# T of a pair made one step ahead of its products, with fewer transposes on TensorE and another order of VectorE's sums and TL

## The chip, the cores and the metric

The kernel runs on one core of a Trainium2 chip. The metric is the time of one execution on the device, in microseconds (us). The profile is of one execution, whose own time stands beside the span that its records cover.

## The reference

`x` is 8 matrices of 512 x 512 in fp32, `T` is 100 such matrices, and `itok` is 8 integers that each choose one matrix of `T`.

```python
def reference(x, itok, T):
    Tb = T[itok - 1]
    return x + jnp.einsum('bij,bjk->bik', Tb, x)
```

## The kernel before

**Tiling.** A unit is one block of 128 output rows of one of the 8 batches, so there are 32 units, four to a batch, and unit U belongs to batch U // 4. Two units are a pair, and the main loop goes over 16 pairs; its step k multiplies units 2k and 2k+1. A product of one unit has a depth of 512, which is 4 matmuls of 128x512. Batch b uses slot b % 3 of `T_sb` and b % 4 of `x_sb`.

**Splitting fp32 into parts.** For accuracy every unit is three products. T and x are each cut into a high part (`TH_r`, `xH`), a low part (`TL`, `xL`) and a combination of the two (`TD_r`, `xD`). TensorE makes `same` = TH x xH + TL x xL (`multiply_high`, `multiply_low`), ScalarE seeds the bank `diff` with a multiple of `same` (`seed`), TensorE adds TD x xD to it (`multiply_diff`), and VectorE forms x - diff in `out_sb` (`sum_up`).

**Making T ready.** A product needs the block of T transposed. Seven units (0 to 3 of batch 0, 4 to 6 of batch 1) are transposed by TensorE against `eye`; the others by VectorE in 32x32 blocks, for which the blocks must already lie exchanged in SBUF. So each of those units is loaded by four DMAs of 64 KB (pieces=G in `T_transfers`), where a unit that TensorE turns is a part of one large DMA. Both kinds write the PSUM tile `turned`, which holds one pair. Then follow ScalarE (`TH_r`, from `turned`), VectorE (`TL`, from `TH_r` and `turned`) and GpSimd (`TD_r`, from `TH_r` and `TL`). `turned` may be overwritten for the next pair when `TL` is made.

**Making x ready**, by halves of a batch, h = 0 to 15: ScalarE makes `xH`, GpSimd `xL`, ScalarE copies `xH` to the PSUM tile `xH_copy`, and VectorE makes `xD`.

**What sets the order.** Each engine executes its own list in the order in which it is written, and semaphores hold it where it needs another's result. `single_units`, `T_pairs`, `x_halves` and `xD_halves` say what is made in which step. In step k >= 2 the kernel makes T of pair k+2, and pairs 2 and 3 are both made in step 1. All DMAs of T and nearly all stores are issued by SyncE's queue, one batch of T after the other, and the stores of batch b come behind T of batch b+3 in that list. `out_sb` has two slots: `sum_up` of the first unit of batch b >= 2 waits on `stored` of the slot, that is, until both stores of batch b-2 have landed.

Of the kernel before, what the change touches and what calls it, by code (L numbers as in the profile page):

```python
# [5 lines left out]
def cond_resid(nc, x, itok, T, out):  # L6
# [11 lines left out]
    B, D, _ = x.shape  # L18
    K = T.shape[0]
    P = 128  # L20
    N = D // P
# [4 lines left out]
    X_SLOTS, T_SLOTS, X_SETS, T_SETS, OUT_SLOTS = 4, 3, 3, 4, 2  # L26
    RADIX = 4096.0
    LEAN = 1.0 - 0.5 / RADIX
    BY_PE = [N, N - 1] + [0] * (B - 2)
    FIRST_X = [(0, 1), (1, 2), (2, 4)]  # L30
    WARM, REWARM = 7, 3
    HALVES = [slice(0, D // 2), slice(D // 2, D)]
# [9 lines left out]
    with ctx:  # L42
# [46 lines left out]

        def single_units(k):
            return [2, 3] if k == 0 else []

        def T_pairs(k):
            return [p for p in {0: [], 1: [2, 3]}.get(k, [k + 2]) if p < PAIRS]

        def x_halves(k):
            return [h for h in [k + 2] if h < 2 * B]

        def xD_halves(k):
            return [h for h in [k + 1] if 2 <= h < 2 * B]

        def by_pe(U):
            return U % N < BY_PE[U // N]

        def turns_by_pe(U):
            return sum(by_pe(V) for V in range(U))
# [10 lines left out]
        def T_transfers(b):  # L119

            if b == 0:
                return {0: (1, 1), 1: (2, 1), 2: (N, 1)}
            pe = BY_PE[b]
            return {n: (min(n + 2, pe), 1) for n in range(0, pe, 2)} | {n: (n + 1, G) for n in range(pe, N)}

        def wait_T_loaded(eng, U):
            b, n = U // N, U % N
# [9 lines left out]
        def load_x(eng, b, tiles=slice(0, N)):  # L137
            eng.dma_start(x_sb[b % X_SLOTS][:, tiles], x_part[b, :, tiles]).then_inc(x_loaded[b % X_SLOTS], 16)

        def load_T(eng, t, b):  # L140
            s = b % T_SLOTS
            for n, (end, pieces) in T_transfers(b).items():
                if pieces == 1:
                    eng.dma_start(T_sb[s][:, n:end], T_rows[bass.ds(t, 1), :, n:end].rearrange("a p n j -> (a p) n j")  # L144
                                  ).then_inc(T_loaded[s][n], 16)
                    continue
                for g in range(G):
                    eng.dma_start(T_sb[s][g * Q:(g + 1) * Q, n].rearrange("q (m c) -> q m c", m=G),
                                  T_part[bass.ds(t, 1), n, g].rearrange("a q m c -> (a q) m c")
                                  ).then_inc(T_loaded[s][n], 16)  # L150
# [4 lines left out]
        @block.sync  # L155
        def _(sp):
            def matrix(entry):
                t = sp.value_load(entry) - 1  # L158
                t = t + (t < 0) * K
                t = t * (t > 0)  # L160
                t = t + (t > K - 1) * (K - 1 - t)
                return sp.snap(t, min_val=0, max_val=K - 1)

            t = matrix(itok_row[0:1, 0:1])
            load_T(sp, t, 0)
            load_x(sp, 1)
            sp.wait_ge(itok_loaded, 16)
            for b in range(1, T_SLOTS):
                load_T(sp, matrix(itok_sb[0:1, b:b + 1]), b)
            for b in range(B - 1):  # L170
                if b + T_SLOTS < B:
                    t = matrix(itok_sb[0:1, b + T_SLOTS:b + T_SLOTS + 1])
                    wait_turned(sp, (b + 1) * N)
                    load_T(sp, t, b + T_SLOTS)
                for n in (2, N):
                    sp.wait_ge(sum_ready, b * N + n)
                    store(sp, b, slice(n - 2, n), stored[b % OUT_SLOTS])
            sp.wait_ge(sum_ready, UNITS - 1)
            store(sp, B - 1, slice(N - 2, N - 1), last_stored)
            sp.wait_ge(sum_ready, UNITS + 1)  # L180
            store(sp, B - 1, slice(N - 1, N), last_stored, HALVES[1])
            sp.wait_ge(last_stored, 16 * 4)
            for s in range(OUT_SLOTS):
                sp.wait_ge(stored[s], 32 * ((B - 2 - s) // OUT_SLOTS + 1))

        @block.scalar
        def _(act):
# [50 lines left out]
            copy_xH_half(0)  # L238
            cut_T(1)
            copy_xH_half(1)  # L240
            for k in range(PAIRS):
                b = k // 2
                seed(2 * k)
                for U in single_units(k)[:1]:
                    cut_T(U)
                for h in x_halves(k):
                    cut_x_half(h)
                for p in T_pairs(k)[:1]:
                    cut_T_pair(p)
                if k % 2 == 0 and k and b + 2 < B:  # L250
                    if b >= 2:
                        act.wait_ge(sum_ready, (b - 1) * N)
                    load_x(act, b + 2)
                seed(2 * k + 1)
                for U in single_units(k)[1:]:
                    cut_T(U)
                for h in x_halves(k):
                    copy_xH_half(h)
                for p in T_pairs(k)[1:]:
                    cut_T_pair(p)  # L260
                if k == 0:
                    load_x(act, 2)
# [6 lines left out]
        def _(pool):  # L269
# [23 lines left out]

            cut_T(0)
            cut_T(1)
            for k in range(PAIRS):
                for U in single_units(k)[:1]:
                    cut_T(U)
                for h in x_halves(k):
                    cut_x_half(h)  # L300
                for U in single_units(k)[1:]:
                    cut_T(U)
                for p in T_pairs(k):
                    cut_T_pair(p)

        @block.vector
        def _(dve):
# [24 lines left out]
            def turn_pair(p):  # L332
                for U in (2 * p, 2 * p + 1):
                    if not by_pe(U):
                        turn(U)
# [23 lines left out]
            cut_x_half(0)  # L359
            cut_T(1)  # L360
            cut_x_half(1)
            for k in range(PAIRS):
                for p in T_pairs(k)[:1]:
                    turn_pair(p)
                for h in xD_halves(k):
                    cut_x_half(h)
                if k:
                    sum_up(2 * k - 1)
                for U in single_units(k):
                    cut_T(U)  # L370
                for p in T_pairs(k)[:1]:
                    cut_T_pair(p)
                for p in T_pairs(k)[1:]:
                    turn_pair(p)
                sum_up(2 * k)
                for p in T_pairs(k)[1:]:
                    cut_T_pair(p)
# [6 lines left out]
        def _(pe):  # L384
# [11 lines left out]
            def turn(U):  # L396
# [9 lines left out]
            def turn_pair(p):  # L406
                for U in (2 * p, 2 * p + 1):
                    if by_pe(U):
                        turn(U)

            def multiply_high(U):
                b, n = U // N, U % N
# [44 lines left out]
            warm_up()  # L457
            turn(0)
            rewarm(REWARM)
            for k in range(PAIRS):  # L460
                multiply_high(2 * k)
                if k == 0:
                    turn(1)
                multiply_low(2 * k)
                for U in single_units(k)[:1]:
                    turn(U)
                for p in T_pairs(k)[:1]:
                    if k != 2:
                        turn_pair(p)
                if k:  # L470
                    multiply_diff(2 * k - 1)
                if k == 2:

                    turn_pair(T_pairs(k)[0])
                multiply_high(2 * k + 1)
                multiply_low(2 * k + 1)
                for U in single_units(k)[1:]:
                    turn(U)
                multiply_diff(2 * k)
                for p in T_pairs(k)[1:]:  # L480
                    turn_pair(p)
            multiply_last_diff(UNITS - 1)


# [14 lines left out]
```

## Time and profile before

| | us |
|---|---|
| median of 3 timed runs | 107.69 (106.44 to 109.64) |
| profiled execution, its own time | 106.63 |
| profiled execution, span of its records | 104.8 |
| TensorE busy in the span (matmuls) | 98.3 |
| VectorE busy | 84.4 |
| GpSimd busy | 73.2 |
| ScalarE busy | 67.2 |

Busy time is the sum of an engine's instructions over the span. Matmuls are pipelined, so an instruction's own time (about 1.07 for the four of a product) is longer than the distance to the next product's start (0.91). The granted TensorE clock was 1.000 over the span.

### The profile page before, as it was taken

The numbers are of one execution on the slowest core, as the hardware profiler recorded it, in microseconds if no ns is written. First come the engines' busy times: TensorE is split into PE (matmuls) and PEld (weight loads), VectorE is DVE, ScalarE is ACT, GpSimd is POOL, SyncE is SP. The second block draws the span as 40 slices with busy tenths as digits, with TensorE's granted clock in tenths as the row PEclk, the third lists the DMA queues.
The fourth block names the chain that finished last, engine by engine and source line by source line (L and its number), as shares of the span: only waits on it lengthen the run. The fifth ranks groups of instructions, "written<-read, shape, count | busy, mean of one in ns | idle before, by whom it ended". The sixth has DMA issues, their size and how long they took to land.

```text
span 104.8 us, 1790 instructions
## 1 busy us (share of the span) xinstructions
PE 98.3 (94%) x452; PEld 82.0 (78%) x452; DVE 84.4 (80%) x96; ACT 67.2 (64%) x86; POOL 73.2 (70%) x38
## 2 busy tenths in 40 slices
PE   4989999999699999999999999999999999999960
PEld 4978888888488887888788888888888888888840
DVE  0174764987999999999999999999999999932250
ACT  0765796687368586877777777686868677711110
POOL 2001569996989797979798989989898969830000
PEclk9999999999999999999999999999999999999999
DMA  1999999996689968996899689987999440422064
GB/s 54 299 258 437 398 236 265 328 216 136 155 245 358 346 157 277 338 352 168 210 326 346 216 245 349 324 278 137 369 242 404 170 203 0 200 117 83 6 259 141
DMA packets 19164, 25.29 MB, mean 241 GB/s; under 512 B 2130, under 2 KB 15186, under 8 KB 18258
## 3 DMA queue, kind: packets, MB, share of 16 engines
q1 hardware_dynamic: 17568, 17.18, 55.1%
q10 hardware_dynamic: 1586, 8.00, 23.0%
q8 instruction: 4, 0.07, 0.3%
q14 instruction: 6, 0.05, 0.1%
HBM read 16.78 MB, written 8.39 MB: 240 GB/s over the span
## 4 chain that ended last, share of the span: by engine, by line
PE 81%; DMA 5%; DVE 5%; ACT 2%; issue 2%; SPq 2%; DVEq 0%
PE same L420 26%; PE same L431 26%; PE diff L442 25%; DMA T_sb<-T 5%; PE turned L403 3%; SPq L158 1%; DVE TL L345 1%; DVE xD L321 1%; DVE turned L328 1%; ACT TH_r L218 1%; ACT xH_copy L205 1%; DVE out_sb L380 1%; DVE out_sb L353 1%; PE same L394 1%; SPq L144 0%
## 5 line engine op out<-in xcount | busy, mean ns | idle before, releaser
L291 POOL TENSOR_TENSOR TD_r<-TH_r,TL 128x1024 fp32r<-128x1024 f32 x14 | 33.8, 2415 | 7.0 <-issue 6.1
L420 PE MATMUL same<-xH,TH_r 128*128 128x512 f32 x128 | 34.6, 392 | 0.0
L442 PE MATMUL diff<-xD,TD_r 128*128 128x512 f32 x124 | 33.7, 392 | 0.9 <-DVE xD L321 0.9
L278 POOL TENSOR_TENSOR xL<-x_sb,xH 128x1024 fp32r<-128x1024 f32 x14 | 33.7, 2409 | 0.9
L431 PE MATMUL same<-xL,TL 128*128 128x512 f32 x128 | 34.4, 390 | 0.0
L226 ACT ACTIVATE diff<-same 128x512 f32<-128x512 f32 x31 | 18.0, 582 | 20.3 <-PE same L431 13.0
L431 PEld LDWEIGHTS same<-xL,TL 128*128 128x128 f32 x128 | 24.0, 188 | 5.0
L420 PEld LDWEIGHTS same<-xH,TH_r 128*128 128x128 f32 x128 | 23.8, 188 | 5.1 <-ACT TH_r L211 0.2
L442 PEld LDWEIGHTS diff<-xD,TD_r 128*128 128x128 f32 x124 | 23.0, 188 | 6.1 <-DVE xD L321 1.3
L328 DVE STREAM_TRANSPOSE turned<-T_sb 128x512 f32<-128x512 f32 x25 | 26.4, 1105 | 0.2
L353 DVE TENSOR_TENSOR out_sb<-x_sb,diff 128x512 f32<-128x512 f32 x31 | 21.2, 684 | 6.1 <-PE diff L442 6.1
L321 DVE SCALAR_TENSOR_TENSOR xD<-xL,xH_copy 128x1024 fp32r<-128x1024 f32 x16 | 19.4, 1215 | 2.4 <-POOL xL L278 1.5
L345 DVE SCALAR_TENSOR_TENSOR TL<-TH_r,turned 128x1024 fp32r<-128x1024 f32 x14 | 17.1, 1220 | 0.7 <-ACT TH_r L218 0.7
L218 ACT ACTIVATE TH_r<-turned 128x1024 fp32r<-128x1024 f32 x14 | 14.4, 1027 | 4.4 <-POOL TD_r L291 2.7
L205 ACT ACTIVATE xH_copy<-xH 128x1024 f32<-128x1024 f32 x16 | 16.4, 1025 | 0.0
L199 ACT ACTIVATE xH<-x_sb 128x1024 fp32r<-128x1024 f32 x14 | 14.8, 1054 | 0.0
L283 POOL TENSOR_TENSOR TD_r<-TH_r,TL 128x512 fp32r<-128x512 f32 x4 | 5.2, 1296 | 10.8 <-DVE TL L339 10.8
L310 DVE TENSOR_TENSOR xL<-x_sb,xH 128x512 fp32r<-128x512 f32 x4 | 2.7, 690 | 5.6 <-ACT xH L190 5.5
L389 PE MATMUL diff<-eye 128*128 128x128 f32 x16 | 3.8, 431 | 1.5 <-POOL eye L272 1.5
L403 PEld LDWEIGHTS turned<-eye,T_sb 128*128 128x128 f32 x28 | 4.2, 206 | 1.1 <-DMA T_sb<-T 0.7
L403 PE MATMUL turned<-eye,T_sb 128*128 128x128 f32 x28 | 4.4, 285 | 0.5 <-DMA T_sb<-T 0.5
L389 PEld LDWEIGHTS diff<-eye 128*128 128x128 f32 x16 | 3.5, 330 | 1.5 <-POOL eye L272 1.5
(20 smaller groups left out, 20.1 us busy)
## 6 DMA issues: line engine op xcount, KB each, us to landing
out<-out_sb SPq DMA_DIRECT2D x14, 512.0 KB, 5.3
T_sb<-T SPq DMA_DIRECT2D x100, 64.0 KB, 4.1
x_sb<-x ACTq DMA_DIRECT2D x6, 1024.0 KB, 6.5
T_sb<-T SPq DMA_DIRECT2D x2, 512.0 KB, 7.5
x_sb<-x SPq DMA_DIRECT2D x1, 1024.0 KB, 8.5
T_sb<-T SPq DMA_DIRECT2D x3, 256.0 KB, 5.7
x_sb<-x ACTq DMA_DIRECT2D x2, 256.0 KB, 3.7
x_sb<-x ACTq DMA_DIRECT2D x1, 512.0 KB, 4.7
```

The lines of the kernel that those rows point to most:

```text
L205: nc.scalar.activation(xH_copy[:], half(xH, h).bitcast(fp32), COPY).then_inc(xH_copied, 2)
L218: nc.scalar.activation(TH_r[p % T_SETS][:], turned[:], COPY, scale=LEAN / RADIX).then_inc(TH_ready, 2)
L226: nc.scalar.activation(diff[U % 2][:], same[U % 2][:], COPY, scale=-(RADIX + 1.0)).then_inc(seeded, 1)
L278: nc.gpsimd.tensor_tensor(half(xL, h), x_sb[b % X_SLOTS][:, i:i + 2], half(xH, h).bitcast(fp32), ALU.subtract).then_inc(xL_ready, 2)
L291: nc.gpsimd.tensor_tensor(TD_r[s][:], TH_r[s][:].bitcast(fp32), TL[s][:].bitcast(fp32), ALU.subtract).then_inc(TD_ready, 2)
L321: nc.vector.scalar_tensor_tensor(half(xD, h), half(xL, h).bitcast(fp32), -RADIX, xH_copy[:], ALU.mult, ALU.add).then_inc(xD_ready, 2)
L328: nc.vector.transpose(turned[:, U % 2].rearrange("p u (m q) -> p m u q", q=Q), T_sb[b % T_SLOTS][:, n].rearrange("p (m c u) -> p m u c", c ...
L345: nc.vector.scalar_tensor_tensor(TL[s][:], TH_r[s][:].bitcast(fp32), -RADIX, turned[:], ALU.mult, ALU.add).then_inc(TL_ready, 2)
L353: nc.vector.tensor_tensor(out_sb[b % OUT_SLOTS][:, n], x_sb[b % X_SLOTS][:, n], diff[U % 2][:], ALU.subtract).then_inc(sum_ready, 1)
L420: nc.tensor.matmul(same[U % 2][:], TH_r[p][:, i, j], xH[s][:, j], start=(j == 0), stop=False)
L431: done = nc.tensor.matmul(same[U % 2][:], TL[p][:, i, j], xL[s][:, j], start=False, stop=(j == N - 1))
L442: done = nc.tensor.matmul(diff[U % 2][:], TD_r[p][:, i, j], xD[s][:, j], start=False, stop=(j == N - 1), skip_group_check=True)
```

## The change

T of pair k+1 is now made in step k, instead of T of pair k+2. TensorE turns units 0, 1 and 2 only; VectorE turns 3 to 31. VectorE makes TL of the new pair ahead of both `sum_up` calls of the step, where one of them stood ahead of it. Batch 0 of T comes in three groups: unit 0, units 1 and 2 in one DMA, and unit 3 in four pieces behind x of batch 1. Batch 1 of T comes in 16 pieces where it came in one DMA for two units, one for the third and four pieces for the last.

```diff
-    BY_PE = [N, N - 1] + [0] * (B - 2)
+    BY_PE = N - 1
...
         def T_pairs(k):
-            return [p for p in {0: [], 1: [2, 3]}.get(k, [k + 2]) if p < PAIRS]
+            return [p for p in [k + 1] if 2 <= p < PAIRS]
...
         def x_halves(k):
+            return [h for h in {0: [2, 3], 1: []}.get(k, [k + 2]) if h < 2 * B]
+
+        def copied_halves(k):
             return [h for h in [k + 2] if h < 2 * B]
...
             if b == 0:
-                return {0: (1, 1), 1: (2, 1), 2: (N, 1)}
-            pe = BY_PE[b]
-            return {n: (min(n + 2, pe), 1) for n in range(0, pe, 2)} | {n: (n + 1, G) for n in range(pe, N)}
+                return {0: (1, 1), 1: (3, 1), 3: (N, G)}
+            return {n: (n + 1, G) for n in range(N)}
...
             t = matrix(itok_row[0:1, 0:1])
-            load_T(sp, t, 0)
+            load_T(sp, t, 0, range(BY_PE))
             load_x(sp, 1)
+            load_T(sp, t, 0, range(BY_PE, N))
             sp.wait_ge(itok_loaded, 16)
...
+            seed(0)
+            cut_T(2)
+            cut_x_half(2)
+            cut_T(3)
+            seed(1)
+            copy_xH_half(2)
+            cut_x_half(3)
+            load_x(act, 2)
+            for k in range(1, PAIRS):
                 b = k // 2
                 seed(2 * k)
...
                 for h in x_halves(k):
                     cut_x_half(h)
-                for p in T_pairs(k)[:1]:
+                for p in T_pairs(k):
                     cut_T_pair(p)
...
+                for h in copied_halves(k):
+                    copy_xH_half(h)
                 seed(2 * k + 1)
...
+            turn(3)
+            cut_T(2)
+            cut_T(3)
+            sum_up(0)
+            for k in range(1, PAIRS):
+                for p in T_pairs(k):
+                    turn(2 * p)
+                    turn(2 * p + 1)
                 for h in xD_halves(k):
                     cut_x_half(h)
-                if k:
-                    sum_up(2 * k - 1)
-                for U in single_units(k):
-                    cut_T(U)
-                for p in T_pairs(k)[:1]:
+                for p in T_pairs(k):
                     cut_T_pair(p)
-                for p in T_pairs(k)[1:]:
-                    turn_pair(p)
+                sum_up(2 * k - 1)
                 sum_up(2 * k)
```

TensorE's list, from the first product on. Before (`same<-xH` is the high product, `same<-xL` the low one, `diff<-xD` the third, `turned<-eye` a unit's transposes):

```order
L420 MATMUL same<-xH,TH_r 128x512 x4
L403 MATMUL turned<-eye,T_sb 128x128 x4
L431 MATMUL same<-xL,TL 128x512 x4
L403 MATMUL turned<-eye,T_sb 128x128 x4
L420 MATMUL same<-xH,TH_r 128x512 x4
L431 MATMUL same<-xL,TL 128x512 x4
L403 MATMUL turned<-eye,T_sb 128x128 x4
L442 MATMUL diff<-xD,TD_r 128x512 x4
L420 MATMUL same<-xH,TH_r 128x512 x4
L431 MATMUL same<-xL,TL 128x512 x4
L403 MATMUL turned<-eye,T_sb 128x128 x8
```

The same stretch of TensorE's list after the change:

```order
L411 MATMUL same<-xH,TH_r 128x512 x4
L399 MATMUL turned<-eye,T_sb 128x128 x4
L422 MATMUL same<-xL,TL 128x512 x4
L399 MATMUL turned<-eye,T_sb 128x128 x4
L411 MATMUL same<-xH,TH_r 128x512 x4
L422 MATMUL same<-xL,TL 128x512 x4
L433 MATMUL diff<-xD,TD_r 128x512 x4
L411 MATMUL same<-xH,TH_r 128x512 x4
L422 MATMUL same<-xL,TL 128x512 x4
L433 MATMUL diff<-xD,TD_r 128x512 x4
```

The transposes of units 3 to 6 are gone from it: four behind the low product of unit 1, eight behind that of unit 2, and a last four further down the list before.

VectorE's list in two steps of the main loop, before (the step begins with the two transposes):

```order
L328 STREAM_TRANSPOSE turned<-T_sb 128x4x4x32 x2
L321 SCALAR_TENSOR_TENSOR xD<-xL,xH_copy 128x1024
L353 TENSOR_TENSOR out_sb<-x_sb,diff 128x512
L345 SCALAR_TENSOR_TENSOR TL<-TH_r,turned 128x1024
L353 TENSOR_TENSOR out_sb<-x_sb,diff 128x512
```

VectorE's list after the change, from its first transpose to the end of the second step:

```order
L331 STREAM_TRANSPOSE turned<-T_sb 128x4x4x32
L337 SCALAR_TENSOR_TENSOR TL<-TH_r,turned 128x512 x2
L351 TENSOR_TENSOR out_sb<-x_sb,diff 128x512
L331 STREAM_TRANSPOSE turned<-T_sb 128x4x4x32 x2
L324 SCALAR_TENSOR_TENSOR xD<-xL,xH_copy 128x1024
L343 SCALAR_TENSOR_TENSOR TL<-TH_r,turned 128x1024
L351 TENSOR_TENSOR out_sb<-x_sb,diff 128x512 x2
```

Between the transposes and TL there were xD and one sum; now there is xD alone, and both sums follow TL.

SyncE's queue, from its first DMA to the first pieces of batch 1 of T, before (128x1024 is two units, 32x4x128 one piece):

```order
L144 DMA T_sb<-T 128x512
L144 ISA
L144 DMA T_sb<-T 128x512
L144 ISA
L144 DMA T_sb<-T 128x1024
L138 DMA x_sb<-x 128x2048
L158 TENSOR_LOAD itok_sb
L144 ISA x2
L144 DMA T_sb<-T 128x1024
L144 ISA
L144 DMA T_sb<-T 128x512
```

SyncE's queue after the change, up to the first piece of batch 1:

```order
L146 DMA T_sb<-T 128x512
L146 ISA
L146 DMA T_sb<-T 128x1024
L138 DMA x_sb<-x 128x2048
L150 ISA
L150 DMA T_sb<-T 32x4x128
L150 ISA
L150 DMA T_sb<-T 32x4x128
L150 ISA
L150 DMA T_sb<-T 32x4x128
```

x of batch 1 moved up by one DMA, and unit 3 became four pieces behind it. Up to the first store the queue issued 3 + 6 + 16 + 16 = 41 DMAs of T, and now 2 + 4 + 16 + 16 + 16 = 54.

## Rows read from the trace of the kernel before

**Rows 1.** The page, busy time of each engine, share of the span.

```profile
PE 98.3 (94%) x452; PEld 82.0 (78%) x452; DVE 84.4 (80%) x96; ACT 67.2 (64%) x86; POOL 73.2 (70%) x38
```

**Rows 2.** Chain that ended last: start us, us, what.

```profile
14.35 0.47 PE turned L403 x4
...
17.59 0.96 PE turned L403 x8
```

**Rows 3.** TensorE in order of time: start, us, engine, line, operation, idle before.

```profile
28.63 0.73 PE L442 MATMUL diff<-xD,TD_r 128*128 128x512 f32 x2 [0.91 <-DVE xD L321]
...
96.43 1.07 PE L442 MATMUL diff<-xD,TD_r 128*128 128x512 f32 x4
```

**Rows 4.** Busy PE, PEld, DVE, ACT, POOL in a stretch, then clock, DMA share, GB/s.

```profile
60.00:80.00 20.00, 20.00 (x90) 16.54 (x89) 20.00 (x24) 14.85 (x19) 17.55 (x9) 1.00 0.95 285
```

**Rows 5.** One step of the main loop in order of time, VectorE and ScalarE.

```profile
47.14 2.10 DVE L328 STREAM_TRANSPOSE turned<-T_sb 128x512 f32<-128x512 f32 x2
49.13 1.21 DVE L321 SCALAR_TENSOR_TENSOR xD<-xL,xH_copy 128x1024 fp32r<-128x1024 f32 x1
49.40 1.03 ACT L218 ACTIVATE TH_r<-turned 128x1024 fp32r<-128x1024 f32 x1 [0.28 <-POOL TD_r L291]
50.26 0.68 DVE L353 TENSOR_TENSOR out_sb<-x_sb,diff 128x512 f32<-128x512 f32 x1
50.85 1.22 DVE L345 SCALAR_TENSOR_TENSOR TL<-TH_r,turned 128x1024 fp32r<-128x1024 f32 x1
51.03 0.58 ACT L226 ACTIVATE diff<-same 128x512 f32<-128x512 f32 x1 [0.61 <-DVE out_sb L353]
51.98 0.69 DVE L353 TENSOR_TENSOR out_sb<-x_sb,diff 128x512 f32<-128x512 f32 x1
52.58 2.11 DVE L328 STREAM_TRANSPOSE turned<-T_sb 128x512 f32<-128x512 f32 x2
```

**Rows 6.** The early step in which TL waited for TH, in order of time.

```profile
22.91 1.02 ACT L218 ACTIVATE TH_r<-turned 128x1024 fp32r<-128x1024 f32 x1
...
24.04 1.22 DVE L345 SCALAR_TENSOR_TENSOR TL<-TH_r,turned 128x1024 fp32r<-128x1024 f32 x1 [0.67 <-ACT TH_r L218]
```

**Rows 7.** The start on VectorE and ScalarE, single units, in order of time.

```profile
12.93 1.22 DVE L321 SCALAR_TENSOR_TENSOR xD<-xL,xH_copy 128x1024 fp32r<-128x1024 f32 x1 [0.48 <-ACT xH_copy L205]
...
15.16 0.59 ACT L211 ACTIVATE TH_r<-turned 128x512 fp32r<-128x512 f32 x1
...
15.78 0.69 DVE L339 SCALAR_TENSOR_TENSOR TL<-TH_r,turned 128x512 fp32r<-128x512 f32 x1 [1.03 <-ACT TH_r L211]
...
16.39 0.68 DVE L353 TENSOR_TENSOR out_sb<-x_sb,diff 128x512 f32<-128x512 f32 x1
```

**Rows 8.** SyncE's queue in order of time: start, us, DMAs issued.

```profile
7.42 21.28 SPq L148 DMA_DIRECT2D T_sb<-T  x36
28.75 0.90 SPq L153 DMA_DIRECT2D out<-out_sb  x2
...
41.11 0.90 SPq L153 DMA_DIRECT2D out<-out_sb  x2
...
52.64 1.01 SPq L153 DMA_DIRECT2D out<-out_sb  x2
...
76.48 1.70 SPq L153 DMA_DIRECT2D out<-out_sb  x2
```

**Rows 9.** Pace of the pieces between 11 and 14 us: ns, first to last.

```profile
L148 SPq DMA_DIRECT2D T_sb<-T x7: 317/317/317, 10.7 to 13.7; - x7
```

**Rows 10.** Issue to landing: stores of batches 0 and 3, then x of batch 1.

```profile
DMA to landing us min/median/max: 6.6/7.1/7.5
...
DMA to landing us min/median/max: 4.5/4.7/5.0
...
DMA to landing us min/median/max: 8.5/8.5/8.5
```

**Rows 11.** VectorE's sum of unit 8, the first that waits on a stored slot.

```profile
41.10 0.68 DVE L353 TENSOR_TENSOR out_sb<-x_sb,diff 128x512 f32<-128x512 f32 x1
```

More of the change, by code:

```diff
@@ L88, in cond_resid @@
         block = ctx.enter_context(nc.Block())
-        def single_units(k):
-            return [2, 3] if k == 0 else []
         def T_pairs(k):
-            return [p for p in {0: [], 1: [2, 3]}.get(k, [k + 2]) if p < PAIRS]
+            return [p for p in [k + 1] if 2 <= p < PAIRS]
         def x_halves(k):
+            return [h for h in {0: [2, 3], 1: []}.get(k, [k + 2]) if h < 2 * B]
+        def copied_halves(k):
             return [h for h in [k + 2] if h < 2 * B]
@@ L104, in by_pe @@
         def by_pe(U):
-            return U % N < BY_PE[U // N]
+            return U < BY_PE
         def turns_by_pe(U):
@@ L138, in load_x, with load_T @@
             eng.dma_start(x_sb[b % X_SLOTS][:, tiles], x_part[b, :, tiles]).then_inc(x_loaded[b % X_SLOTS], 16)
-        def load_T(eng, t, b):
+        def load_T(eng, t, b, blocks=range(N)):
             s = b % T_SLOTS
             for n, (end, pieces) in T_transfers(b).items():
+                if n not in blocks:
+                    continue
                 if pieces == 1:
@@ L240, in _ @@
             copy_xH_half(1)
-            for k in range(PAIRS):
+            seed(0)
[7 more added lines that the diff above has]
+            for k in range(1, PAIRS):
                 b = k // 2
                 seed(2 * k)
-                for U in single_units(k)[:1]:
-                    cut_T(U)
                 for h in x_halves(k):
                     cut_x_half(h)
-                for p in T_pairs(k)[:1]:
+                for p in T_pairs(k):
                     cut_T_pair(p)
-                if k % 2 == 0 and k and b + 2 < B:
+                if k % 2 == 0 and b + 2 < B:
                     if b >= 2:
@@ L253, in _ @@
                     load_x(act, b + 2)
+                for h in copied_halves(k):
+                    copy_xH_half(h)
                 seed(2 * k + 1)
[L255 to L258, printed above, removed]
-                for p in T_pairs(k)[1:]:
-                    cut_T_pair(p)
-                if k == 0:
-                    load_x(act, 2)
             act.wait_ge(sum_ready, (B - 1) * N + 2)
@@ L295, in _ @@
             cut_T(1)
-            for k in range(PAIRS):
-                for U in single_units(k)[:1]:
-                    cut_T(U)
+            cut_x_half(2)
+            cut_T(2)
+            cut_x_half(3)
+            cut_T(3)
+            for k in range(1, PAIRS):
                 for h in x_halves(k):
                     cut_x_half(h)
-                for U in single_units(k)[1:]:
-                    cut_T(U)
                 for p in T_pairs(k):
@@ L330, in turn @@
                                     ).then_inc(turned_by_dve, 1)
[L332 to L335, printed above, removed]
             def cut_T(U):
@@ L361, in _ @@
             cut_x_half(1)
-            for k in range(PAIRS):
-                for p in T_pairs(k)[:1]:
-                    turn_pair(p)
+            turn(3)
+            cut_T(2)
+            cut_T(3)
+            sum_up(0)
+            for k in range(1, PAIRS):
+                for p in T_pairs(k):
+                    turn(2 * p)
+                    turn(2 * p + 1)
                 for h in xD_halves(k):
                     cut_x_half(h)
-                if k:
-                    sum_up(2 * k - 1)
-                for U in single_units(k):
-                    cut_T(U)
-                for p in T_pairs(k)[:1]:
+                for p in T_pairs(k):
                     cut_T_pair(p)
-                for p in T_pairs(k)[1:]:
-                    turn_pair(p)
+                sum_up(2 * k - 1)
                 sum_up(2 * k)
-                for p in T_pairs(k)[1:]:
-                    cut_T_pair(p)
             for i, cols in enumerate(HALVES):
@@ L404, in turn @@
                 done.then_inc(turned_by_pe, 1)
[L406 to L409, printed above, removed]
             def multiply_high(U):
@@ L459, in _ @@
             rewarm(REWARM)
-            for k in range(PAIRS):
+            multiply_high(0)
+            turn(1)
+            multiply_low(0)
+            turn(2)
+            multiply_high(1)
+            multiply_low(1)
+            multiply_diff(0)
+            for k in range(1, PAIRS):
                 multiply_high(2 * k)
-                if k == 0:
-                    turn(1)
                 multiply_low(2 * k)
[L465 to L474, printed above, removed]
+                multiply_diff(2 * k - 1)
                 multiply_high(2 * k + 1)
                 multiply_low(2 * k + 1)
-                for U in single_units(k)[1:]:
-                    turn(U)
                 multiply_diff(2 * k)
-                for p in T_pairs(k)[1:]:
-                    turn_pair(p)
             multiply_last_diff(UNITS - 1)
```

## The prediction

> **What bounds the kernel now.** I read the page first: TensorE's matmuls fill 94% of the span, VectorE 80% and GpSimd 70% [rows 1]. Then the chain that ended last, which is TensorE almost throughout. A share over the span hides what happens in the main loop, so I asked for a stretch: between 60 and 80 us TensorE is busy for 20.00 of 20 us, and VectorE too [rows 4]. The reader should see there that two engines are full at once. One step of the loop takes 47.14 to 52.58 = 5.44 us on VectorE [rows 5], which is also the six products of TensorE. VectorE has nothing to spare, and whatever adds a wait to its step makes the step longer.
>
> By the Trainium skill, page "Perfetto Trace Analysis", section "Identifying the Most-Contended Engine", occupancy ranks VectorE, while TensorE goes by LDWEIGHTS busy; here those are 20.00 and 16.54 of 20 us [rows 4]. The page would call VectorE the engine to relieve, and this change gives it four more transposes. At 1.05 each (half of 2.10 [rows 5]) that rule would add 4.2 us if none of it lay in idle time; the sum below doesn't use it, since it follows VectorE's list instruction by instruction.
>
> **The change, part by part.** The sum is made against the profiled execution's own 106.63, which lies 1.06 below the median of 107.69 and inside the three runs' range. What the start and the drain add outside the span I leave as it is.
>
> *Removed from TensorE.* Sixteen transposes: four for 0.47 on the chain, eight for 0.96 [rows 2], and four more of the same shape, 0.47: 1.90 us. The loop's early stall, 0.91 us in which TensorE waited for xD behind a late pair of transposes [rows 3], also may go. If TensorE alone set the time, the change would be worth 2.8 us.
>
> *VectorE's start.* xD of half 1 begins at 12.93 [rows 7]; xD to the next instruction is 1.13 [rows 5], so turn(3) starts at 14.06. It takes 1.05 and ScalarE's TH starts 0.16 after transposes end (47.14 + 2.10 to 49.40 [rows 5]), takes 0.59, TL starts 0.03 behind it and the next instruction 0.61 later (15.16 + 0.59 to 15.78, to 16.39 [rows 7]): the sum of unit 0 at 16.50, and 0.60 later, at 17.10, step 1 begins. This takes for granted that unit 3 has landed by 14.06. Its four pieces now stand behind x of batch 1, which took 8.5 us to land [rows 10] from about 4.4; one place earlier it lands near 12.5, and 256 KB behind it need 0.6 to 2 us. So this costs 0 to 0.5; I take 0.
>
> *VectorE's step.* Before, xD and one sum lay between the transposes and TL, and together they covered ScalarE's TH: TH ended at 50.43, and VectorE came to TL at 50.85 [rows 5]. Now only xD lies there. From the start of the transposes: 2.10 + 0.16 + TH 1.03 + 0.03 to 0.11 until TL starts, the 0.11 being the one pair for which TL did wait (22.91 + 1.02 to 24.04 [rows 6]). That is 3.32 to 3.40, where xD alone would let TL go at 1.99 + 1.13 = 3.12. So VectorE idles 0.20 to 0.28 in each step. Then TL to sum 1.13, two sums of 0.60: the step is 3.36 + 2.33 = **5.69** (5.65 to 5.73), against TensorE's 5.44. ScalarE is in time for it: seed 0.5 and xH 1.06 end about 0.5 ahead of TH. GpSimd has 4.8 us of work in 5.69. Behind VectorE's late sums stand the seeds: the sum of unit 2k-1 starts 4.49 into the step, takes 0.68, the seed starts 0.09 later and takes 0.58 [rows 5], and with 0.05 to hand over TensorE's diff of unit 2k+1 can start 5.89 into step k. From step 2 on that is later than TensorE comes to it: without waits it would come to diff of unit 3 at 22.7 (14.35, when diff of unit 0 can start now that four transposes are gone, plus nine products of 0.91 and the drift), VectorE allows it at 17.10 + 5.89 = 22.99. From there the gap only grows, so VectorE's list sets the time.
>
> *To the end by VectorE alone.* Step 14, the last with transposes, starts at 17.10 + 13 x 5.69 = 91.07; diff of unit 29 at 96.96. It was at 96.43 [rows 3], and what follows it is as before. So gain and loss nearly cancel: +0.5 us (0 to 1.5, with 13 x 0.04 either way and a late unit 3).
>
> *SyncE's queue.* This is what the diff doesn't say. The queue now issues 54 DMAs of T where it issued 41 ahead of the first store, 13 more, and a piece takes 0.50 (10.7 to 13.7 for six distances [rows 9]): 6.5 us. Batch 0's stores went out at 28.75 [rows 8]. They now go at 34.9: 35.25 by pace, 34.3 if the slow pieces of before (36 took 21.28, 0.59 each [rows 8]) come at 0.50 too. The second of them, 0.45 later, lands 5.0 to 7.5 after [rows 10], 6.2 in the middle: 41.6 (39.8 to 43.2). VectorE's sum of unit 8 waits for it. It was at 41.10 [rows 11] and would now be wanted in step 4, which starts at 34.17, at 34.17 + 4.49 + 0.60 = 39.26. Before, 4 us were to spare; now the wait is 2.3 us (0.5 to 4), with everything on VectorE queued behind it, and two steps later TensorE behind that.
>
> The waits come back every second step. From the first to the fifth pair of stores the queue took 76.48 - 28.75 = 47.73, or 11.93 a batch (12.36 and 11.53 for the first two) [rows 8], and VectorE's two steps take 11.38. So the queue falls behind VectorE and becomes the bound. The fifth second store goes out near 76.48 + 6.2 + 0.6 = 83.3 if the queue keeps all of its slow pieces, and near 80.5 if those vanish (of the 3.3 us by which the first 36 exceed their pace about 2, the rest being two reads of the next index, and the 0.8 by which the first batch exceeds the second); I take 82.0, nearer the first, for the traffic is the same. It lands 5.7 later, at 87.7 (85 to 89.5). VectorE without waits would want it at 17.10 + 11 x 5.69 + 5.09 = 84.78. So 2.9 us of waits in all (0.2 to 4.7). Step 13 then starts at 88.35, step 14 at 94.04, diff of unit 29 at 99.93: 3.5 later than 96.43. No later store waits behind T.
>
> **Sum:** 106.63 + 0.5 + 3.0 = 110.1 (107.1 to 111.9 by the ends of the two terms). The median of before is 1.06 above its profiled execution and its lowest run 0.2 below, so I add 0.2 for a median: **110.3**.
>
> By the Trainium skill, "Perfetto Trace Analysis", section "What 'DMA-bound' means", a kernel can be bound on the sequencer that issues DMAs, and large descriptors are the cure; the change goes the other way: of five large DMAs of T three become sixteen pieces of 64 KB. The queue's solid 0.50 pace agrees; the page gives no price.
>
> **Rivals.**
> *VectorE alone.* The stores land in time, since fewer DMAs are in flight at once around 35 us, and the queue runs at its 0.50. For it: x of batch 3 no longer falls together with the stores of batch 0, and landings of 4.5 to 5.0 exist [rows 10]. Against: the queue's slow pieces recur in each batch. Time 107.1, within 2%.
> *TensorE keeps the lead* (the other side). If ScalarE's TH were over when xD ends, VectorE's step stays at 5.44, the 0.20 to 0.28 being zero, and the stores land in time as well; then step 14 starts at 17.10 + 13 x 5.44 = 87.8, and TensorE's own 2.8 us are the gain: 103.9. It decides at 0.24 us a step. Against: the 0.16 and the 1.03 hold in the step of [rows 5] to the hundredth.
> *Both, and a bad start.* Unit 3 lands after 14.5 or batch 2 of x late, TensorE stalls in the first steps, and the queue keeps all its slow pieces: 110.1 + 0.5 + 1.5 = 112.1.
> *The change does nothing:* not possible, since three lists differ in instructions.
>
> **How the numbers follow.** Forecast 0.55 (about a fifth of it under 2% slower), VectorE alone 0.22, TensorE in the lead 0.08, bad start 0.15. Two per cent, about what a measurement can tell here, is 2.1 us. Slower by more: 0.44 + 0.15 = 0.59, with a little of the second case 0.60; within 2%: 0.32; faster: 0.08. The range goes from 106.7, just under the second case, to 112.8, and leaves out the third case and the tail of the last.
>
> **What the profile after would show.** VectorE's TL with an idle time of 0.2 to 0.3 ahead of it that ScalarE's TH ends, in nearly every step; TH starting 0.16 behind the transposes; a step of 5.69 between such waits. Batch 0's stores issued near 35. The sums of units 8, 16 and 24 starting when a store lands, ScalarE's seed behind a sum as what TensorE's diff waits for, and TensorE under 95% busy in the loop. If the sums of units 8 to 24 show no wait, the queue's term is wrong; if TL shows none, VectorE's step is. A landing of the second store before 39.3 makes the forecast wrong by itself.

## Result and the profile after

The changed kernel is slower: the ratio to the kernel before is 1.045, with a 95% interval of 1.036 to 1.054. The profiled execution took 112.92 us with a span of 111.1, against 106.63 and 104.8. Of its twelve executions eight ran with a mean granted TensorE clock of 0.964 to 0.970, took 113.6 to 115.6, and are left out of the ratio, so that the median of all ten timed ones, 114.79 against 107.68, lies above the range that was forecast. The ratio gives 112.5 us for a median of 107.68.

The page's busy times and a stretch of the main loop, after, answer [rows 1] and [rows 4]:

```profile
PE 101.9 (92%) x436; PEld 78.3 (70%) x436; DVE 89.3 (80%) x100; ACT 68.6 (62%) x86; POOL 73.1 (66%) x38
```

```profile
60.00:80.00 20.00, 20.00 (x85) 15.45 (x84) 18.53 (x21) 14.23 (x18) 15.88 (x7) 1.00 0.92 270
```

TensorE still reads as busy for 20.00 of 20 us, because a matmul that is held is shown longer: the third product that waited for its seed at 54.45 is drawn with 1.20 us, and the next one with 1.07. The count says it better: 85 matmuls where there were 90. VectorE is idle for 1.5 us of 20 where it had no idle time at all.

One step of the loop on VectorE, after, in order of time (the brackets are the idle time ahead and who ended it); it answers [rows 5]:

```profile
54.24 2.10 DVE L331 STREAM_TRANSPOSE turned<-T_sb 128x512 f32<-128x512 f32 x2
56.25 1.20 DVE L324 SCALAR_TENSOR_TENSOR xD<-xL,xH_copy 128x1024 fp32r<-128x1024 f32 x1
57.63 1.22 DVE L343 SCALAR_TENSOR_TENSOR TL<-TH_r,turned 128x1024 fp32r<-128x1024 f32 x1 [0.18 <-ACT TH_r L221]
58.77 1.28 DVE L351 TENSOR_TENSOR out_sb<-x_sb,diff 128x512 f32<-128x512 f32 x2
59.96 2.10 DVE L331 STREAM_TRANSPOSE turned<-T_sb 128x512 f32<-128x512 f32 x2
```

and ScalarE's part of it:

```profile
55.02 1.05 ACT L202 ACTIVATE xH<-x_sb 128x1024 fp32r<-128x1024 f32 x1
56.50 1.03 ACT L221 ACTIVATE TH_r<-turned 128x1024 fp32r<-128x1024 f32 x1 [0.43 <-issue]
```

The step is 59.96 - 54.24 = 5.72 us; it was 5.44. TH starts 0.16 behind the transposes (54.24 + 2.10 = 56.34) and ScalarE idled 0.43 ahead of it, so ScalarE is in time. TH ends at 57.53, and TL follows 0.10 later, with 0.18 of idle time ahead of it. Without a wait the instruction behind xD starts 1.13 after it; here TL starts 57.63 - 56.25 = 1.38 after it, so the wait costs 0.25.

The sums of units 8, 20 and 24 on VectorE, and the last step with transposes, after, answer [rows 11]:

```profile
42.20 0.69 DVE L351 TENSOR_TENSOR out_sb<-x_sb,diff 128x512 f32<-128x512 f32 x1 [2.29 <-DMA out<-out_sb]
...
77.54 0.69 DVE L351 TENSOR_TENSOR out_sb<-x_sb,diff 128x512 f32<-128x512 f32 x1 [0.92 <-DMA out<-out_sb]
...
90.33 0.69 DVE L351 TENSOR_TENSOR out_sb<-x_sb,diff 128x512 f32<-128x512 f32 x1 [1.27 <-DMA out<-out_sb]
...
96.65 2.07 DVE L331 STREAM_TRANSPOSE turned<-T_sb 128x512 f32<-128x512 f32 x2
```

Three waits for a store that has not landed, 4.5 us together. The sum of unit 16, one of the three for which a wait was forecast, had none, and unit 20 had one instead. SyncE's queue, after, answers [rows 8]:

```profile
4.41 31.39 SPq L150 DMA_DIRECT2D T_sb<-T  x52
35.86 0.90 SPq L155 DMA_DIRECT2D out<-out_sb  x2
...
47.81 0.90 SPq L155 DMA_DIRECT2D out<-out_sb  x2
...
59.81 0.90 SPq L155 DMA_DIRECT2D out<-out_sb  x2
...
71.89 0.90 SPq L155 DMA_DIRECT2D out<-out_sb  x2
...
85.00 23.38 SPq L155 DMA_DIRECT2D out<-out_sb  x8
```

The first store goes out at 35.86 instead of 28.75, and from the first to the fifth pair the queue takes 49.14 us, 12.29 a batch, where VectorE's two steps take 11.44. The batches are not alike: three took 11.95 to 12.08, and the last 13.11. Issue to landing of batch 0's two stores, after, answers [rows 10]:

```profile
DMA to landing us min/median/max: 3.0/4.4/5.8
```

The longest waits, after (engine and line, who ended them: us in total, times, longest):

```profile
ACT diff L229 <- DVE out_sb L351: 19.0, 17, 2.4
...
PEld diff L433 <- ACT diff L229: 6.3, 15, 0.5
DVE out_sb L351 <- DMA out<-out_sb: 4.5, 3, 2.3
```

This is the way to TensorE: ScalarE's seed waits for VectorE's sum in 17 cases, and TensorE's third product waits for the seed in 15. TensorE's diff of unit 29, after, answers the last line of [rows 3]:

```profile
102.55 1.21 PE L433 MATMUL diff<-xD,TD_r 128*128 128x512 f32 x4
```

It is 6.12 us later than 96.43, and the span is 6.3 longer. The chain that ended last, which before was TensorE for 81% of the span, now runs through SyncE's queue:

```profile
SPq 45%; issue 16%; DVE 12%; PE 10%; DMA 8%; ACT 4%; DVEq 0%; ACTq 0%
```

### The profile page after: what moved, and what is told of

Read it like the earlier page. It is cut to its first block, busy times and chain, and to the rows that moved or that the text cites. A ratio compares the mean times of both kernels' runs of the same rounds, so it can differ in the third digit from the quotient of the medians.

```text
span 111.1 us, 1802 instructions
## 1 busy us (share of the span) xinstructions
PE 101.9 (92%) x436; PEld 78.3 (70%) x436; DVE 89.3 (80%) x100; ACT 68.6 (62%) x86; POOL 73.1 (66%) x38
## 4 chain that ended last, share of the span: by engine, by line
SPq 45%; issue 16%; DVE 12%; PE 10%; DMA 8%; ACT 4%; DVEq 0%; ACTq 0%
SPq L150 37%; DMA out<-out_sb 8%; DVE turned L331 5%; PE diff L433 4%; ACT TH_r L221 4%; DVE TL L343 3%; SPq L160 3%; SPq L155 3%; DVE out_sb L351 3%; PE same L411 2%; PE same L422 2%; SPq L146 1%; ACT diff L229 1%; PE diff L443 1%; PE same L443 0%
## 5 line engine op out<-in xcount | busy, mean ns | idle before, releaser
L281 POOL TENSOR_TENSOR xL<-x_sb,xH 128x1024 fp32r<-128x1024 f32 x14 | 33.7, 2408 | 11.7 <-ACT xH L202 11.6
L411 PE MATMUL same<-xH,TH_r 128*128 128x512 f32 x128 | 34.9, 394 | 2.2 <-issue 2.2
L433 PE MATMUL diff<-xD,TD_r 128*128 128x512 f32 x124 | 35.1, 405 | 0.3
L422 PE MATMUL same<-xL,TL 128*128 128x512 f32 x128 | 35.0, 395 | 0.4
L331 DVE STREAM_TRANSPOSE turned<-T_sb 128x512 f32<-128x512 f32 x29 | 30.5, 1094 | 0.0
L433 PEld LDWEIGHTS diff<-xD,TD_r 128*128 128x128 f32 x124 | 22.1, 188 | 10.2 <-ACT diff L229 6.3
L351 DVE TENSOR_TENSOR out_sb<-x_sb,diff 128x512 f32<-128x512 f32 x31 | 20.2, 681 | 7.9 <-DMA out<-out_sb 4.5
L193 ACT ACTIVATE xH<-x_sb 128x512 fp32r<-128x512 f32 x4 | 2.4, 626 | 2.1 <-DMA x_sb<-x 2.1
L214 ACT ACTIVATE TH_r<-turned 128x512 fp32r<-128x512 f32 x4 | 2.4, 597 | 2.1 <-PE turned L399 1.6
```

Source lines behind the costliest of these rows:

```text
L281: nc.gpsimd.tensor_tensor(half(xL, h), x_sb[b % X_SLOTS][:, i:i + 2], half(xH, h).bitcast(fp32), ALU.subtract).then_inc(xL_ready, 2)
L331: nc.vector.transpose(turned[:, U % 2].rearrange("p u (m q) -> p m u q", q=Q), T_sb[b % T_SLOTS][:, n].rearrange("p (m c u) -> p m u c", c ...
L351: nc.vector.tensor_tensor(out_sb[b % OUT_SLOTS][:, n], x_sb[b % X_SLOTS][:, n], diff[U % 2][:], ALU.subtract).then_inc(sum_ready, 1)
L411: nc.tensor.matmul(same[U % 2][:], TH_r[p][:, i, j], xH[s][:, j], start=(j == 0), stop=False)
L422: done = nc.tensor.matmul(same[U % 2][:], TL[p][:, i, j], xL[s][:, j], start=False, stop=(j == N - 1))
L433: done = nc.tensor.matmul(diff[U % 2][:], TD_r[p][:, i, j], xD[s][:, j], start=False, stop=(j == N - 1), skip_group_check=True)
```

## Experiments

Times are medians of four executions where nothing else is said; the kernel before had medians of 107.49, 107.6 and 107.59 beside the three sets of runs.

### Three slots of out_sb

```diff
-    X_SLOTS, T_SLOTS, X_SETS, T_SETS, OUT_SLOTS = 4, 3, 3, 4, 2
+    X_SLOTS, T_SLOTS, X_SETS, T_SETS, OUT_SLOTS = 4, 3, 3, 4, 3
```

> The changed kernel with three slots of out_sb instead of two, all else the same. Theory (VectorE's sums of units 8, 20 and 24 wait 2.29, 0.92 and 1.27 us for stores that the longer list of T's DMAs pushed back): these waits go, VectorE's step stays at 5.72 with TL idle 0.18 behind ScalarE's TH, the last step with transposes starts near 17.6 + 13 x 5.72 = 92.0 instead of 96.65, and the time is near 108.2 (ratio to the kernel before 1.01). Rival (the queue of SyncE is the bound in itself, and T would be late next): another wait, for T, takes the place, and the time stays above 110.

Measured: 108.64 us, ratio 1.012 (1.005 to 1.018). SyncE's queue is as late as before, and VectorE's TL still waits. From this kernel's trace, the queue, then one TL on VectorE:

```profile
36.12 0.90 SPq L155 DMA_DIRECT2D out<-out_sb  x2
```

```profile
72.93 1.22 DVE L343 SCALAR_TENSOR_TENSOR TL<-TH_r,turned 128x1024 fp32r<-128x1024 f32 x1 [0.18 <-ACT TH_r L221]
```

No sum waits for a store any more, and no other wait took the place. So the stores' landing cost 3.3% of the 4.5%, by way of the slots and not by SyncE's queue as such.

### TL between the two sums, two slots

```diff
+                sum_up(2 * k - 1)
                 for p in T_pairs(k):
                     cut_T_pair(p)
-                sum_up(2 * k - 1)
                 sum_up(2 * k)
```

> The changed kernel with TL again between the two sums of a step, two slots of out_sb. Theory (the store waits set the time whatever VectorE's step is): TL has no idle time ahead of it and a step between waits is 5.44, but the sums of the first units of batches wait longer for the same stores, since SyncE's queue takes near 12 us a batch; the time falls by 0.3 to 1 from 112.2 to about 111.5. Rival (VectorE's order is the main cost, 0.28 us in each of 13 steps): the time falls by the whole 3.6, to 108.6.

Measured: 109.8, 111.63, 112.68 and 113.52 us, too far apart for a ratio. In its trace TL has no idle time, and the sums of units 8, 20 and 24 wait for the stores, 7.5 us together. The first of them:

```profile
45.47 0.69 DVE L351 TENSOR_TENSOR out_sb<-x_sb,diff 128x512 f32<-128x512 f32 x1 [6.51 <-DMA out<-out_sb]
```

The last step with transposes starts at 96.42, where it was 96.65: in these two traces the longer waits took back what VectorE's order gave. The 6.51 is longer than I had foreseen. VectorE was ready 0.95 earlier than in the changed kernel, and the store landed 3.3 later, 8.6 us behind its issue instead of 5.8. What the order is worth while the stores are late stays open: the lowest and the highest of the four both lie 2.0 us below the lowest and the highest of the changed kernel's executions, 111.78 and 115.57, which is more than the 0.3 to 1 of the theory and less than the 3.6 of the rival.

### Both: three slots and TL between the sums

The two edits above together, in the changed kernel.

> Three slots of out_sb and TL between the sums, both in the changed kernel. Theory (two costs that hide each other, both on VectorE; without them TensorE sets the time and keeps the gain of the transposes that it no longer makes): step 5.44, TensorE without idle time in the loop, time near 104.5, faster than the kernel before by 2 to 3 per cent. Rival (a third cost, such as T or x of a batch late with the lead of one step): above 106.

Measured: 104.74 us, ratio 0.977 (0.972 to 0.981), faster than both kernels; whether it beats the one before by 2% is open. A step of VectorE, and the stretch of 60 to 80 us, in this kernel's trace:

```profile
66.33 2.10 DVE L331 STREAM_TRANSPOSE turned<-T_sb 128x512 f32<-128x512 f32 x2
68.30 1.25 DVE L324 SCALAR_TENSOR_TENSOR xD<-xL,xH_copy 128x1024 fp32r<-128x1024 f32 x1
69.42 0.71 DVE L351 TENSOR_TENSOR out_sb<-x_sb,diff 128x512 f32<-128x512 f32 x1
70.01 1.25 DVE L343 SCALAR_TENSOR_TENSOR TL<-TH_r,turned 128x1024 fp32r<-128x1024 f32 x1
71.14 0.72 DVE L351 TENSOR_TENSOR out_sb<-x_sb,diff 128x512 f32<-128x512 f32 x1
71.74 2.09 DVE L331 STREAM_TRANSPOSE turned<-T_sb 128x512 f32<-128x512 f32 x2
```

```profile
60.00:80.00 20.00, 20.00 (x90) 16.58 (x89) 20.00 (x23) 13.73 (x19) 17.45 (x9) 1.00 0.98 294
```

The step is 5.41 and TensorE makes its 90 matmuls again. Between the kernel with three slots alone and this one lies VectorE's order, 3.5%, or 3.9 us, where 13 steps of 0.28 are 3.6; what remains against the kernel before, some 2.5 us faster, is near the 2.8 that was forecast for sixteen transposes less on TensorE and the early stall. In this trace TensorE waits for xD nowhere. No run takes the transposes alone, so this last part is argued and not shown.

### Stores earlier in the queue, two slots

```diff
-                    load_T(sp, t, b + T_SLOTS)
+                    load_T(sp, t, b + T_SLOTS, range(1))
                 for n in (2, N):
                     sp.wait_ge(sum_ready, b * N + n)
                     store(sp, b, slice(n - 2, n), stored[b % OUT_SLOTS])
+                if b + T_SLOTS < B:
+                    load_T(sp, t, b + T_SLOTS, range(1, N))
```

> The changed kernel with the stores of batch b issued behind the first unit of T of batch b+3 instead of behind all four; two slots, order of VectorE as in the change. Theory (only the place of the stores in SyncE's queue makes them late): batch 0's stores go out near 29.5 instead of 35.9, no sum waits for a store, time near 108.2 as with three slots. Rival (the queue as a whole is too slow): T of the later batches comes 1 to 6 us later and VectorE's transposes wait for it, time above 110.

Measured: 108.37 us (six executions), ratio 1.008 (1.005 to 1.011), the same as with a third slot. Only the place of the stores differs here, so the lateness of the stores is what cost the time. The trace is of the longest of the six, 110.96 us. In it the step is 5.72 and no sum waits for a store, and from step 1 on T is there in time. Its queue issued the first T 1.8 us later than that of the changed kernel, and unit 3 was waited for:

```profile
17.33 1.10 DVE L333 STREAM_TRANSPOSE turned<-T_sb 128x512 f32<-128x512 f32 x1 [1.65 <-DMA T_sb<-T]
```

That is the bad start of the prediction's third case. It isn't in the changed kernel's own trace, where this transpose begins at 14.57 without a wait.

### Stores earlier, and TL between the sums

The last edit together with that of "TL between the two sums, two slots".

> The changed kernel with TL between the two sums and the stores of batch b behind the first unit of T of batch b+3; two slots of out_sb. Theory (the slot is not needed, only stores that go out in time): as with three slots and TL between, 104.7 (ratio 0.977). Rival (SyncE's queue, near 11.7 us a batch against 10.9 for TensorE, makes T late in the second half when the stores no longer hide it): 106 or more, with VectorE's transposes waiting for T of batch 6 or 7.

Measured: 105.93 to 110.79 us over ten executions, with a median of 108.21; the ratio, from the two shortest of them, is 0.989 (0.982 to 0.995). The rival was right here, if not on the place: in the trace VectorE's transposes wait for T twice, at units 17 and 21, which belong to batches 4 and 5 and not 6 or 7.

```profile
52.66 1.10 DVE L333 STREAM_TRANSPOSE turned<-T_sb 128x512 f32<-128x512 f32 x1 [1.49 <-DMA T_sb<-T]
...
66.01 1.10 DVE L333 STREAM_TRANSPOSE turned<-T_sb 128x512 f32<-128x512 f32 x1 [2.39 <-DMA T_sb<-T]
```

With a step of 5.4 the queue, at 11.4 to 12.0 us a batch in this trace, is too slow to give both T and the stores in time in an order that puts stores first. A third slot takes the stores out of the race and leaves T first; that is why it is the better remedy.

### The kernel before with TL ahead of both sums

```diff
+                for p in T_pairs(k)[:1]:
+                    if k >= 2:
+                        cut_T_pair(p)
                 if k:
                     sum_up(2 * k - 1)
                 for U in single_units(k):
                     cut_T(U)
                 for p in T_pairs(k)[:1]:
-                    cut_T_pair(p)
+                    if k < 2:
+                        cut_T_pair(p)
```

> The kernel before with only VectorE's order changed: TL of the pair ahead of both sums from step 2 on, with T still made two steps ahead and TensorE turning seven units. Theory (TL then waits for ScalarE's TH, 0.18 idle and 0.28 us a step, and VectorE becomes the bound once the slack of the seeds, about 1.2 us, is used up): step 5.72, 12 steps, 3.4 - 1.2 = 2.2 us slower, time near 109.5, ratio 1.02. Rival (with T two steps ahead TL's wait harms nobody): ratio 1.00.

Measured: 113.23 us, ratio 1.051 (1.043 to 1.059). The direction was right and the size wrong by more than double. The step is 5.91 and not 5.72. From this kernel's trace, VectorE and ScalarE in order of time:

```profile
42.83 1.28 DVE L353 TENSOR_TENSOR out_sb<-x_sb,diff 128x512 f32<-128x512 f32 x2
...
43.60 0.58 ACT L226 ACTIVATE diff<-same 128x512 f32<-128x512 f32 x1 [2.02 <-DVE out_sb L353]
...
44.10 1.02 ACT L205 ACTIVATE xH_copy<-xH 128x1024 f32<-128x1024 f32 x1
...
45.05 0.57 ACT L226 ACTIVATE diff<-same 128x512 f32<-128x512 f32 x1
...
45.52 1.06 ACT L199 ACTIVATE xH<-x_sb 128x1024 fp32r<-128x1024 f32 x1
...
46.47 1.03 ACT L218 ACTIVATE TH_r<-turned 128x1024 fp32r<-128x1024 f32 x1
...
47.60 1.22 DVE L345 SCALAR_TENSOR_TENSOR TL<-TH_r,turned 128x1024 fp32r<-128x1024 f32 x1 [0.37 <-ACT TH_r L218]
```

This is a circle over two engines: the sum releases a seed, and behind that seed in ScalarE's list stand the copy of xH, another seed, xH and then TH, without a gap, and TL waits for TH and the next sum for TL. ScalarE's list, not the hop to it, makes TL wait 0.37. With 12 steps of 0.47 that is 5.6 us, and 5.6 were measured; the 1.2 us of slack that I had taken off do not show.

### ScalarE's copy ahead of the second seed, in the kernel before

The last kernel, with one more edit in ScalarE's loop, the order of which the change had altered too:

```diff
+                for h in x_halves(k):
+                    if k >= 2:
+                        copy_xH_half(h)
                 seed(2 * k + 1)
...
                 for h in x_halves(k):
-                    copy_xH_half(h)
+                    if k < 2:
+                        copy_xH_half(h)
```

> The kernel before with TL ahead of both sums, and from step 2 on ScalarE's copy of xH ahead of the second seed of the step as in the changed kernel. Theory (the 0.19 us a step beyond 5.72 in the same kernel without this came from ScalarE, whose list ran seed, copy, seed, xH, TH behind VectorE's late sum and so reached TH only 0.37 us of idle too late for TL): TL idle 0.18, step 5.72, 12 x 0.19 = 2.3 us less than 113.2, so near 111.0, ratio 1.03. Rival (the 0.19 is from something else, such as ports shared with GpSimd): step stays at 5.91, ratio 1.05.

Measured: 110.69 us, ratio 1.033 (1.025 to 1.042). Its trace on VectorE:

```profile
46.04 1.22 DVE L349 SCALAR_TENSOR_TENSOR TL<-TH_r,turned 128x1024 fp32r<-128x1024 f32 x1 [0.18 <-ACT TH_r L218]
...
51.76 1.22 DVE L349 SCALAR_TENSOR_TENSOR TL<-TH_r,turned 128x1024 fp32r<-128x1024 f32 x1 [0.18 <-ACT TH_r L218]
```

The step is 5.72 again and 2.5 us are back, so it was ScalarE's order that made TL wait longer.

### The copy behind the second seed, in the changed kernel with three slots

```diff
+                seed(2 * k + 1)
                 for h in copied_halves(k):
                     copy_xH_half(h)
-                seed(2 * k + 1)
```

> The changed kernel with three slots, TL ahead of both sums, and ScalarE's copy of xH moved back behind the second seed of a step, where it stood before the change. Theory: the same chain seed, copy, seed, xH, TH makes TL wait 0.37 and the step 5.91, 13 x 0.19 = 2.5 us more than 108.6, so near 111.1, ratio 1.035. Rival: 5.72 and ratio 1.01 as with three slots alone.

Measured: 110.86 us, ratio 1.033 (1.027 to 1.040), 2.2 us more than with three slots alone. Its trace:

```profile
50.73 1.22 DVE L343 SCALAR_TENSOR_TENSOR TL<-TH_r,turned 128x1024 fp32r<-128x1024 f32 x1 [0.35 <-ACT TH_r L221]
...
56.65 1.22 DVE L343 SCALAR_TENSOR_TENSOR TL<-TH_r,turned 128x1024 fp32r<-128x1024 f32 x1 [0.38 <-ACT TH_r L221]
```

Put in and taken out, in either kernel, the copy's place is worth 0.19 us a step, when the seeds wait for late sums.

### The kernel before with 13 more DMAs in SyncE's queue

```diff
+        spare = sb("spare", [P, N, D], fp32)
+        spare_loaded = sem("spare_loaded")
...
                     load_T(sp, t, b + T_SLOTS)
+                    if b == 0:
+                        for i in range(13):
+                            n, g = i // G, i % G
+                            sp.dma_start(spare[g * Q:(g + 1) * Q, n].rearrange("q (m c) -> q m c", m=G),
+                                         T_part[bass.ds(t, 1), n, g].rearrange("a q m c -> (a q) m c")
+                                         ).then_inc(spare_loaded, 16)
...
+            sp.wait_ge(spare_loaded, 16 * 13)
```

> The kernel before with 13 further pieces of T loaded into an unused tile ahead of the first store in SyncE's queue, which computes nothing and only lengthens the queue. Theory (the longer list makes the stores late and the sums of first units wait): batch 0's stores go out near 35.5, the wait at the sum of unit 8 is 0 to 2 us, at the sums of units 20 and 24 more since the queue takes 11.9 a batch against 10.9; 2 to 4 us slower in all, ratio 1.02 to 1.04. Rival (the waits in the changed kernel came from the shorter lead or from VectorE's longer step): no store wait, ratio 1.00.

Measured: 110.19, 112.04, 113.64 and 114.7 us against 107.6, too uneven for a ratio; the lowest is 2.4% above. Its queue, and then its VectorE:

```profile
30.55 6.46 SPq L180 DMA_DIRECT2D spare<-T  x13
37.06 0.90 SPq L155 DMA_DIRECT2D out<-out_sb  x2
```

```profile
42.11 0.69 DVE L362 TENSOR_TENSOR out_sb<-x_sb,diff 128x512 f32<-128x512 f32 x1 [0.28 <-DMA out<-out_sb]
...
48.99 2.11 DVE L337 STREAM_TRANSPOSE turned<-T_sb 128x512 f32<-128x512 f32 x2 [0.75 <-DMA T_sb<-T]
...
57.42 0.69 DVE L362 TENSOR_TENSOR out_sb<-x_sb,diff 128x512 f32<-128x512 f32 x1 [3.49 <-DMA out<-out_sb]
```

Thirteen DMAs that nobody reads take 6.46 us of the queue and give waits of the same kind to a kernel in which nothing else was touched. Where they fall differs: at units 8 and 12 and not at 20 and 24, and with one wait for T that I had not foreseen. These DMAs also move 0.85 MB that the change doesn't move, so this run alone can't tell the length of the queue from the traffic; the run with the stores earlier in the queue does, since it moves the same bytes as the changed kernel.

### x of batch 1 behind all of T of batch 0

In the kernel with three slots and TL between the sums:

```diff
-            load_T(sp, t, 0, range(BY_PE))
+            load_T(sp, t, 0)
             load_x(sp, 1)
-            load_T(sp, t, 0, range(BY_PE, N))
```

> Three slots and TL between the sums, and x of batch 1 again behind all of T of batch 0. Theory (the place of x against the four pieces of unit 3 is worth little, since both land before they are wanted): within 0.4 us of 104.7. Rival (unit 3 behind x lands late at times, or x behind the pieces does): 0.5 us or more either way in the start, seen as VectorE's transpose of unit 3 or ScalarE's xH waiting for a DMA.

Measured: 104.78 us, ratio 0.979 (0.970 to 0.988), against 104.74. This part of the change makes no difference that these runs can tell.

## Why the prediction was right

**How close it was.** Both terms of the sum, the place of the first wait and the direction came as forecast, and the runs show them apart: with a third slot 3.3% of the 4.5% went, and with TL back between the sums the rest and more. The size was short. The forecast put the kernel 2.6 us above the median of before and the ratio puts it 4.8 above; diff of unit 29 was to come 3.5 us later and came 6.1 later. The 112.5 lies 0.3 inside the range, and the profiled execution itself, 112.92, lies 0.1 outside, so that the range held only just. The term that was mis-sized is SyncE's queue with the stores' waits.

**VectorE's step.** Forecast 5.69, with 0.20 to 0.28 of it for TL's wait; measured 5.72, with 0.25. Putting TL back between the sums, with the stores out of the way, moved the kernel by 3.5%, so the term is shown, not only seen. The 0.03 a step too little is the hand-over from TH to TL, for which I took the middle of 0.03 and 0.11 and which is 0.10 in the loop.

**SyncE's queue and the stores.** Forecast: first store at 34.9, second landed at 41.6, waits of 2.9 us in all. Measured: 35.86, 42.1 and 4.5. The first wait, forecast with 2.3, was 2.29. The later ones were forecast with 0.6 together and were 2.2. From the first to the fifth pair I had let the queue take about 11.7 us a batch, less than the 11.93 of before, "for the traffic is the same", which is a reason for keeping all of its slow pieces; it took 12.29, more than before, and most of the excess lies in the last batch with its 13.11. Why that batch was slower no run shows. So the fifth second store, forecast at 82.0 and at 83.3 at the latest, went out at 86.67, 4.7 late; it landed 3.6 behind its issue where 5.7 had been assumed, which gave 2.1 back. That two errors went against each other here is luck. In all 1.6 us too little of waits, of the 2.6 by which diff of unit 29 came later than the forecast 99.93. The start, half a microsecond later (step 1 at 17.60, not 17.10), and 13 x 0.03 of the step are the rest. The first TL on VectorE stood at 9.41 in the trace of before and at 9.91 in this one; in the traces of the experiments whose start was left alone it stands between 9.53 and 10.54, so half a microsecond is within what differs from one execution to the next.

**What counts in the sum.** VectorE alone was forecast at +0.5 (0 to 1.5) and came out at 1.2% or 1.3 us with three slots. TensorE in the lead was forecast at 103.9, 2.7 us under the profiled execution; with both of VectorE's waits gone it is 104.74, 2.75 under the median of 107.49.

**The signs.** TL's wait, TH 0.16 behind the transposes, ScalarE's seed behind a sum and the first store near 35 all came. Two did not: the waits stood at units 8, 20 and 24 and not at 8, 16 and 24, and TensorE did not read as under 95% busy in the loop, but as 20.00 of 20 us.

**The rule on the most-contended engine.** By the Trainium skill's "Perfetto Trace Analysis", section "Identifying the Most-Contended Engine", VectorE was the engine to look at, and the trace agrees: its step of 5.72 held TensorE. The 4.2 us that I had worked out beside it for four more transposes did not come: the kernel with both waits gone makes all 29 transposes on VectorE and is faster. The four new ones begin before 25 us, where VectorE had idle time: in the trace of before it was busy for 2.71 of the 5 us from 15 to 20 us.

**What I did not see.** I checked that ScalarE would reach TH in time by its list after the change, and took its new order for granted. Run in the list of before, the same late sums cost 0.19 us a step more. The moved copy was a part of the change that saved about 2.3 us, and my forecast would have been short by that if the diff had left it out.

## What to carry to other kernels

When two engines are both full in the loop, look at what lies between an instruction that hands over to a third engine and the one that takes the result back: here one sum of 0.6 us covered a hand-over that costs 0.28 a step once it is gone. Count the DMAs that a change puts ahead of the stores in a queue that issues one each 0.5 us, and ask which buffer waits for those stores to land; slack that was 4 us can be gone without a line of the diff that speaks of stores. Two such waits on one engine can hide each other in part, so take both away before judging either: here one edit gave 3.3%, the second a further 3.5%, and the second alone nothing that its runs could tell for sure.

## What the runs showed of the hardware that I had not expected

TensorE's clock fell during a wait. In the kernel with TL between the sums and two slots, TensorE did nothing from about 43 us to 46.9, held by the 6.51 us wait, and the granted clock, the first number behind POOL's, went from 1.00 to 0.50, that is from 2.4 to 1.2 GHz, and was back at 1.00 for the stretch from 54:

```profile
42.00:44.00 2.00, 1.04 (x5) 0.54 (x3) 0.00 (x0) 0.00 (x0) 0.00 (x0) 1.00 1.02 371
44.00:46.00 2.00, 0.00 (x0) 0.00 (x0) 0.53 (x1) 0.00 (x0) 0.00 (x0) 0.83 1.20 226
46.00:48.00 2.00, 1.11 (x3) 0.92 (x4) 2.00 (x3) 1.54 (x2) 0.06 (x1) 0.50 0.90 208
48.00:50.00 2.00, 1.52 (x4) 0.74 (x3) 2.00 (x4) 1.64 (x2) 2.00 (x1) 0.50 0.78 290
50.00:54.00 4.00, 4.00 (x15) 3.10 (x14) 4.00 (x5) 2.08 (x4) 2.72 (x2) 0.73 0.65 228
54.00:60.00 6.00, 6.00 (x28) 4.99 (x27) 5.92 (x7) 4.42 (x7) 4.83 (x3) 1.00 0.88 274
```

The Trainium skill's page "TensorE: Matmul & The Clock Gate" says in its Part 1 that an idle TensorE is put back to 1.2 GHz until it has been busy again; the trace agrees.

At the lower clock TensorE's four matmuls of a product took 2.07 and 2.04 us where they take 1.07. The changed kernel's wait at unit 8 left TensorE idle for 1.35 us, and in its trace the granted clock stayed at 1.00 there.
